# Staging one weight in a buffer of the value tiles, and splitting it two steps earlier

**Trace summary.** One profiled execution on the slowest core, in us unless ns is written; L12 is line 12 of the kernel. 1 busy time (PEld: TensorE's weight loads), 2 busy tenths in 40 slices (PEclk: granted clock), 3 DMA queues, 4 the chain that ended last, 5 costly groups with the idle time before them and its releaser, 6 DMA issues. The chain is left out here.

```text
span 819.9 us, 34983 instructions
## 1 busy us (share of the span) xinstructions
PE 747.2 (91%) x12705; PEld 690.4 (84%) x12706; DVE 583.8 (71%) x1580; ACT 571.5 (70%) x1180; POOL 488.9 (60%) x1071
## 2 busy tenths in 40 slices
PE   5799999999999999999999999999999771888881
PEld 5689999999999999999999999999999661788881
DVE  4356778777877778787877777878877824577771
ACT  3667778787777787878778777877787521566660
POOL 2454566666666666666666666666666534477774
PEclk8989999999999999999999999999999775799996
DMA  4750011010001111101111101001000100655430
GB/s 124 226 146 20 20 34 34 30 30 30 30 30 30 30 37 33 35 30 37 35 31 37 30 30 30 30 30 30 21 22 23 34 14 26 173 157 151 144 101 1
DMA packets 50525, 43.90 MB, mean 54 GB/s; under 512 B 14632, under 2 KB 46026, under 8 KB 50474
## 3 DMA queue, kind: packets, MB, share of 16 engines
q1 hardware_dynamic: 43898, 30.53, 13.4%
q0 software_dynamic: 5632, 12.67, 4.4%
q10 hardware_dynamic: 944, 0.01, 0.1%
HBM read 28.55 MB, written 15.68 MB: 54 GB/s over the span
## 5 line engine op out<-in xcount | busy, mean ns | idle before, releaser
L450 POOL TENSOR_TENSOR probs<-probs,row_inv 128x1024 f32<-128x1024 f32 x64 | 122.1, 1907 | 45.9 <-DVE row_inv L1069 45.2
L570 ACT ACTIVATE KT<-psJ 128x512 f32<-128x512 f32 x128 | 76.1, 595 | 52.8 <-PE psJ L745 50.0
L1064 DVE TENSOR_REDUCE row_sum<-probs 128x16 f32<-128x1024 f32 x64 | 77.7, 1215 | 40.0 <-ACT probs L616 40.0
L610 ACT ACTIVATE PTs<-psT 128x512 f32<-128x512 f32 x128 | 75.9, 593 | 37.6 <-PE psT L839 37.6
L1077 DVE TENSOR_TENSOR OT_l<-psO,OT_h 128x1024 fp32r<-128x1024 f32 x64 | 78.1, 1221 | 22.9 <-ACT OT_h L603 22.9
L570 ACT ACTIVATE V<-psJ 128x512 f32<-128x512 f32 x128 | 73.1, 598 | 25.8 <-PE psJ L745 22.5
L1049 DVE TENSOR_REDUCE row_max<-psS 128x16 f32<-128x1024 f32 x64 | 75.6, 1181 | 13.0 <-PE psS L802 13.0
L616 ACT ACTIVATE probs<-probs 128x1024 f32<-128x1024 f32 x64 | 67.8, 1059 | 23.4 <-DVE probs L1056 23.3
L839 PE MATMUL psT<-ident,probs 128*128 128x128 f32 x512 | 79.8, 278 | 3.2 <-POOL probs L450 2.4
L743 PE MATMUL psJ<-CT_h,Wk_h 96*128 96x256 f32 x256 | 78.1, 305 | 4.3 <-ACT QT L570 3.7
L486 POOL DMA_INDIRECT rows_by_expert<-rows,place_i x64 | 64.5, 1008 | 25.5 <-issue 25.5
(11 more groups left out here) (202 smaller groups left out, 2195.0 us busy)
## 6 DMA issues: line engine op xcount, KB each, us to landing
V<-rows_by_expert SPq DMA_DIRECT2D x40, 129.0 KB
QT<-rows_by_expert SPq DMA_DIRECT2D x40, 129.0 KB, 2.1
x_in<-in_x_dram SPq DMA_DIRECT2D x32, 128.0 KB, 2.1
x_res<-in_x_dram SPq DMA_DIRECT2D x32, 128.0 KB, 2.1
c_in<-in_ctx_dram SPq DMA_DIRECT2D x32, 96.0 KB, 2.3
rows_by_expert<-pad_row SPq DMA_DIRECT2D x1, 1806.0 KB, 11.8
w_sb<-in_L_ffn_w_dram SPq DMA_DIRECT2D x1, 1792.0 KB, 8.4
rows_by_expert<-rows,place_i POOLq DMA_INDIRECT x64, 2.6
```

The source lines that it names most:

```text
L450: pool.tensor_tensor(pr, pr, row_inv[:, p.k % 2, :].unsqueeze(2).to_broadcast([P, 16, SEQ]), ALU.mult).then_inc(s_norm, 1)
L570: act.activation(dst, psJ[n % 2][:, :], ACT.Copy).then_inc(s_jobev, 1)
L610: act.activation(PTs[:, (p.k - 1) % 2, half, :], psT[:, :], ACT.Copy).then_inc(s_ptev, 1)
L1064: dve.tensor_reduce(row_sum[:, :], pr, AX.X, ALU.add).then_inc(s_sum, 1)
```

**Old kernel.**

| | us |
|---|---|
| median of 3 executions | 821.64 |
| lowest, highest | 815.59, 822.52 |
| the profiled execution, and its span | 821.64, 819.9 |
| TensorE matmul busy in the span | 747.2 (91%) |
| VectorE, ScalarE, GpSimd busy | 583.8, 571.5, 488.9 |

**Reference program.**

```
q = layernorm(layernorm(x)) @ Wq      k, v = layernorm(ctx) @ Wk, Wv
x = x + tanh(g_xattn) * (softmax(q k^T / 8) v) @ Wo
n = layernorm(x);  e = argmax(n @ router_w);  w = softmax(n @ router_w)[e]
x = x + tanh(g_ffn) * w * (gelu(n @ w1[e] + b1[e]) @ w2[e] + b2[e])
```

**Patch.** The raw copy of Wo is staged in the quarter of `V` that values jobs 10 and 11 of group 1 write in step 1, and no longer in a buffer of its own. `high(3)` and `low(3)` move from the end of step 2 to the end of step 0, and TensorE's wait for `low(3)` from before the output projection of step 3 to before the scores of step 1. In step 0 the input normalisation (ScalarE) and the input statistics (VectorE) take the place that they have in all other even steps.

```diff
-        raw_v, raw_o = Vf[0:C, HALF:HALF + INNER], sb("raw_o", [P, M8 * D])[:, :]
+        raw_v, raw_o = Vf[0:C, HALF:HALF + INNER], Vf[:, HALF + INNER:HALF + 2 * INNER]
...
 # ScalarE, step(p), even steps
-                    if not (p.fixed and p.s == 0):
-                        norm_in(p)
+                    norm_in(p)
                     values_high(p)
                     job(p, 0)
                     job(p, 1)
-                    if p.fixed and p.s == 0:
-                        norm_in(p)
                     expo(p)
...
                     job(p, 7)
-                    if p.fixed and p.s == 2:
+                    if p.fixed and p.s == 0:
                         high(3)
...
 # TensorE, step(p), odd steps
                 if p.odd:
+                    if p.fixed and p.s == 1:
+                        pe.wait_ge(s_wl, 4)
                     scores(p)
...
                     job(p, 11)
-                    if p.fixed and p.s == 3:
-                        pe.wait_ge(s_wl, 4)
                     out_proj(p)
...
 # VectorE, step(p), even steps
-                    if not (p.fixed and p.s == 0):
-                        stats_in(p)
-                        means_in(p)
+                    stats_in(p)
+                    means_in(p)
                     scores_max(p)
                     scores_sub(p)
-                    if p.fixed and p.s == 0:
-                        stats_in(p)
-                        means_in(p)
...
                     sums(p)
-                    if p.fixed and p.s == 2:
+                    if p.fixed and p.s == 0:
                         low(3)
```

**Estimate beforehand.** It took TensorE as the bound, fed by ScalarE in the first two pair steps and nearly always busy later. Some 4.5 us of delay less 2 us returned cost 2.5: 821.6 + 2.5 = 824.1, predicted as 824.0 us, range 818.0 to 829.0.

**Outcome.** New time over old: 1.0073, so slower.

| | before | after |
|---|---|---|
| median, us | 817.57 (11 executions) | 824.04 (11 executions) |
| lowest, highest | 815.19, 822.52 | 822.79, 824.94 |
| the profiled execution, and its span | 821.64, 819.9 | 822.65, 820.9 |
| TensorE, VectorE, ScalarE, GpSimd busy | 747.2, 583.8, 571.5, 488.9 | 742.8, 584.0, 570.9, 487.0 |

The ratio is 1.0073, 95% interval 1.005 to 1.0096: the kernel became some 6 us slower. The two profiled executions differ by 1.0 us only, since the one of before lay near the top of its spread. So the totals of the two profiles say little here; stretches of them do.

The account below looks back on a forecast made before the run.

Parts of the forecast that it names:

- 821.6 + 2.5: Whole kernel: the 821.6 us taken for the kernel before plus a net cost of 2.5 us, giving 824.1 us.
- the prediction's term was 3.1: Before step 1's scores: TensorE waits for the last key eviction (0.60), Wo_h (1.07) and Wo_l (1.23), with hand-overs about 3.1 us.
- I take 2 us as the likeliest return: First steps: work postponed past the low clock at 42 to 44 us runs twice as fast, giving back 2 us.
- the other outcome: First steps: the two pauses bring another low-clock stretch, and none of the up to 2 us comes back.
- the forecast's 4.5 us of delay: Step 1: its scores start some 4.5 us late, after the late query evictions and the wait for Wo's parts.
- The 1.4 us for the normalisation ahead of two evictions: Step 0, ScalarE: normalisation goes ahead of two query evictions; the next query evictions and TensorE's next jobs come about 1.4 us later.
- I credit with nothing: Steps 2 and 3: 2.3 us leaving ScalarE and VectorE gains nothing, since TensorE was busy there.

**Why the prediction was right on the time and wrong on the size of the change.**

It said 824.0 us, 818 to 829, and 824.04 was measured, by way of 821.6 + 2.5. The measured change is +6.5 us against 11 executions of the kernel before and +4.7 against a further 10 of it. The sum came out because two errors cancelled.

**The main cause**, as forecast: TensorE waits for Wo's low part before the scores of step 1. The eviction (0.60 us), the high part (1.05) and the low part (1.22) follow one another, and TensorE is idle for 2.98 us; the prediction's term was 3.1. Two traces with the normalisation first and the clock at 1.00 from 34 to 50 us differ in where Wo is staged and split, and in dummy matmuls in the pauses of the latter: their first seven steps took 68.66 us with Wo the old way and 71.72 with it the new way, 3.1 us more. With the wait moved to the job that overwrites the raw Wo, the kernel took 821.1 us instead of 824.0; with Wo's move alone and the old order of step 0 it took 822.6. TensorE is busy for 539.5 of the 540 us from 100 to 640 us, and from step 7 to the last scores every kernel took 546.0 to 546.3 us, so nothing is given back there.

**The step that failed: "I take 2 us as the likeliest return."** The prediction read a clock of 0.50 in the trace of before where the paused work would have run, and expected it to run at full rate later. It named the other outcome, that the pauses bring another low stretch, and gave it no weight in the sum. That is what came. In the changed kernel the clock was at 1.00 when the pause began and at 0.50 for 3.4 us from just before its end; the 64 score matmuls took 1.99 us again. With dummy matmuls in the pauses the clock stayed at 1.00, the scores came no sooner, and the first seven steps took 71.72 us instead of 73.06: the changed kernel still pays 1.3 us for low clock. What came back is the difference between the forecast's 4.5 us of delay and what these steps lost: 4.5 - 3.3 = 1.2 us against the trace that the prediction read (69.79 us, 6.8 us of low clock), and 4.5 - 4.4 = 0.1 us against a second trace of the same code (68.67 us, 3.4 of low clock). The 2 us were too much for the score matmuls alone as well: at full clock they take 1.16 us instead of 1.99, not half. The Trainium skill, "TensorE: Matmul & The Clock Gate", section "Terms", puts the penalty of low clock at about half the time spent in it, an estimate of 1.7 us for 3.4; the measured 1.3 us lies a little under it. TensorE was still idle for the first 0.3 us of the 3.4, which explains a part of this. It is no general price: another trace, with TensorE paced by ScalarE's evictions, had 10.2 us of low clock and reached the scores of step 2 only 2.2 us later than one with none (21.95 and 19.80 us after those of step 0).

**The base was off too.** The 821.64 us, the median of three executions, lay near the top of a spread from 815 to 822.5 us; the median over 11 is 817.57. The profile was of that one execution, which had 6.8 us of low clock in the first steps; a second trace of the same code had 3.4 and took 3.6 us less, 1.1 us of it in these steps and 2.0 behind the last scores.

**The 1.4 us for the normalisation ahead of two evictions** is there in the trace and not in the time. TensorE's waits for query evictions grew from 3.7 to 5.6 us, because ScalarE now idles 2.0 us for GpSimd's result with evictions pending. The exponential began 8.7 us after the scores of step 0 instead of 7.0, 1.8 us later and not 1.4: ScalarE waited 0.77 us for VectorE's subtraction, which the forecast had left out. But with this order alone the kernel took 819.0 us, and a copy of the kernel before took 819.3. In the trace of the order alone the low clock that followed the pause of the kernel before was absent, and steps 0 to 7 took 68.66 us against 68.67. That trace of the kernel before had 3.4 us of low clock. As much more cost 1.1 us between its two traces and 1.3 us behind the changed kernel's pause, so the order's own cost is some 1.1 to 1.3 us, an estimate, and the clock paid it back in this trace. Whether the order keeps the clock up, or that was chance, one trace can't tell: three kernels with the same instructions up to that pause had 0, 0 and 10.2 us of low clock just behind it.

**"I credit with nothing" what leaves steps 2 and 3**, that is Wo's two parts, held: from the scores of step 2 to those of step 4 it is 20.8 us in the profiled execution of before and in that of after. What was overlooked is the other end: Wo's split in its new place stands ahead of the reduction of step 1's scores on VectorE. In the changed kernel that cost nothing: with its pauses filled it took 5.38 us from the scores of step 1 to those of step 2, and 5.39 us with Wo the old way and the normalisation first. With the wait moved later and the pauses filled, though, the reduction began 1.6 us after the scores were there, and TensorE lost 0.8 us before the scores of step 2.

Steps 0 to 7 account for 73.06 - 68.67 = 4.4 us of the change, measured against the second trace of before; in the same two traces the time up to the scores of step 0 fell by 1.2 us and the end grew by 1.6. The rest, up to the measured 6.5, is of the size by which one kernel's own end varies: 172.0 and 174.0 us from the last scores to the end in two traces of the same code, with a clock of 0.80 and 0.78 there. How much low clock falls into an execution goes with its time, but it does not explain the bulk of the change: with the same mean clock of 0.949 the kernel before took 817.3 us and the changed one 823.0 (medians of 16 and 5 executions). What starts the low stretches at the end, and whether the change has any part in the rest, stays open. The Trainium skill says on the same page, in the section "What's actually happening", that the number of matmuls that run at the low clock when a kernel starts varies from run to run of one kernel; the traces here show the like later on, with 6.8 and 3.4 us of low clock from 34 to 50 us in two executions of identical code.

**What to carry to other kernels.**

Reusing a buffer turns its next write into a deadline: put the wait directly ahead of that write, not ahead of the step that contains it. Here that is a matter of 2.9 us out of a cost of 4.7 to 6.5. When a pause of the busiest engine moves, count the low clock that may follow it as a cost of the pause, and take no credit for low clock that one trace of before happened to show. And where executions of the kernel before spread by more than the change you look for, compare stretches between fixed events, as the scores of two steps, rather than whole spans.

**What the runs showed of the hardware.**

Not expected: how loosely low clock follows a pause. A pause of 3.0 us with identical instructions ahead of it was followed at once by 10.2 us at 0.50 in one execution and by none in two others. In both traces with dummy matmuls in the pauses the clock stayed at 1.00 from 34 to 50 us, and both kernels' executions had a mean clock of 0.948 to 0.953, where the changed kernel's had 0.943 to 0.949. The executions of the kernel before split by it: up to 818.5 us at 0.949 or more, from 818.2 us at 0.948 or less.
